# Attention outputs of six groups split by GpSimd, and four attention steps in another order

### What is the reference?

```python
h = tok(x)                                        # 592 tokens x 256
Q, K, V = (heads(layernorm(h) @ W + b) for W, b in (q, k, v))   # 16 heads x 64
attn = softmax(Q @ K.T, axis=-1)                  # within one image, 37 tokens
h = h + (attn @ V) @ Wo + bo
y = experts_top2(layernorm(h))                    # 8 experts, 256 -> 1024 -> 256, gelu
return h + y
```

### What was edited?

For the first six groups (all with the first four pairs of heads) ScalarE copies the product with V unrounded into a new tile, oT_raw. It lies where oT_lo lies: the subtraction overwrites it. GpSimd makes both parts from it, after its two multiplications of the group two steps later: a copy that rounds (oT_hi), then a subtraction (oT_lo). VectorE's subtraction is left out for these groups, and their PSUM bank is free after ScalarE's copy. In steps 2 to 5 TensorE's order becomes scores, product with V, both projection units, transposes (before: scores, unit, product with V, unit, transposes); the first unit uses the second bank of the transposes. VectorE takes both row maxima first and takes a step's second unit in the next step.

```diff
+        oT_raw = sb("oT_raw", [128, PAIRS, TOKENS], f32, r_own[0])
...
+        POOL_SPLITS = len(AT)
+        W_FIRST = range(2, len(AT))
...
         def late_bank(k):
+            if any(EARLY + k == LATE_AT[step, 0] for step in W_FIRST):
+                return bank[E_BANKS[1]]
             return bank[6 if k in (1, 3) else LATE_QK_BANK]
...
                     pool.tensor_tensor(e, e, row_inv[0:n, g % 2, b, :].unsqueeze(2).to_broadcast([n, 4, n]),
                                        ALU.mult).then_inc(norm_ready, 1)
+                if 2 <= g < POOL_SPLITS + 2:
+                    o, a = GROUPS[g - 2]
+                    s, n = AT[a]
+                    raw, hi, lo = (x[:, 4 * o:4 * o + 4, s:s + n] for x in (oT_raw, oT_hi, oT_lo))
+                    pool.wait_ge(oT_ready, g - 1)
+                    pool.tensor_copy(hi, raw).then_inc(oT_hi_ready, 1)
+                    pool.wait_ge(oT_hi_ready, g - 1)
+                    pool.tensor_tensor(lo, raw, hi.bitcast(f32), ALU.subtract).then_inc(oT_split_ready, 1)
...
-                act.activation(oT_hi[:, 4 * o:4 * o + 4, s:s + n],
+                dst = oT_raw if g < POOL_SPLITS else oT_hi
+                act.activation(dst[:, 4 * o:4 * o + 4, s:s + n],
...
             def low_oT(g):
+                if g < POOL_SPLITS:
+                    return
...
+                if step in W_FIRST:
+                    row_max(step, 1)
+                    if step - 1 in W_FIRST:
+                        late_qk(late_unit(step - 1, 1))
+                    late_qk(late_unit(step, 0))
+                    inverse_sums(step, 0)
+                    low_oT(step - 2)
+                    if step + 1 not in W_FIRST:
+                        late_qk(late_unit(step, 1))
+                    copy_eT(step - 1)
+                    inverse_sums(step, 1)
+                    continue
...
                 if before:
-                    pe.wait_ge(oT_lo_ready, before[-1] + 1)
+                    if before[-1] < POOL_SPLITS:
+                        pe.wait_ge(oT_ready, before[-1] + 1)
+                    else:
+                        pe.wait_ge(oT_lo_ready, before[-1] - POOL_SPLITS + 1)
...
-                    pe.wait_ge(oT_lo_ready, len(AT) + (s + n - 1) // W3 + 1)
+                    pe.wait_ge(oT_split_ready, POOL_SPLITS)
+                    pe.wait_ge(oT_lo_ready, (s + n - 1) // W3 + 1)
...
+                if step in W_FIRST:
+                    weigh_v(step - 2)
+                    project_qk(late_unit(step, 0))
+                    project_qk(late_unit(step, 1))
+                    transpose_e(step - 1, (0,))
+                    pe.wait_ge(qk1_ready, late_unit(step, 0) - EARLY + 1)
+                    transpose_e(step - 1, (1,))
+                    continue
...
-                    pe.wait_ge(oT_lo_ready, NG)
+                    pe.wait_ge(oT_lo_ready, NG - POOL_SPLITS)
```

More of the change, by code:

```diff
@@ L201, in build @@
         mask_ready = sem("mask_ready")
+        oT_hi_ready, oT_split_ready = sems("oT_hi_ready oT_split_ready")
         v_grouped, wT_hi_ready, wT_lo_ready, split_hi_ready, split_lo0_ready, split_lo_ready = sems(
```

### What did one profiled run look like?

The page is one execution under the profiler, slowest core; times in us unless marked ns, Lnnn a source line. Parts: engine busy times, 40 slices in busy tenths (PEclk is TensorE's granted clock), DMA queues, the critical chain, the costliest instruction groups (busy, mean ns, idle before and its releaser), DMA issues.

```text
span 180.1 us, 4154 instructions
## 1 busy us (share of the span) xinstructions
PE 173.0 (96%) x1513; PEld 157.7 (88%) x1513; DVE 120.5 (67%) x284; ACT 114.8 (64%) x389; POOL 85.7 (48%) x81
## 2 busy tenths in 40 slices
PE   7999999999999999999999999999999999999990
PEld 2799887899978888888898999979899999999980
DVE  0855685795266788888947779889757556665540
ACT  3155796265589988869958342765946666765720
POOL 1048869797023444446451035205506577485833
PEclk9999999999999999999999999999999999999997
DMA  5999946766700000019411049899119999422112
GB/s 170 391 408 410 372 115 195 169 143 190 278 4 0 0 4 0 7 17 331 165 71 60 0 126 344 284 392 362 36 22 380 242 348 367 112 22 25 22 22 22
DMA packets 17601, 29.84 MB, mean 166 GB/s; under 512 B 1730, under 2 KB 13186, under 8 KB 17489
## 3 DMA queue, kind: packets, MB, share of 16 engines
q1 hardware_dynamic: 16270, 27.88, 46.8%
q0 software_dynamic: 896, 0.79, 3.6%
q10 hardware_dynamic: 416, 0.92, 1.4%
HBM read 25.76 MB, written 1.39 MB: 151 GB/s over the span
## 4 chain that ended last, share of the span: by engine, by line
PE 85%; ACT 5%; DVE 4%; issue 2%; DMA 2%; POOLq 1%; POOL 1%; DVEq 0%; ACTq 0%
PE bank L1362 15%; PE bank L1102 13%; PE bank L1379 11%; PE bank L1206 8%; PE bank L1074 8%; PE bank L1186 4%; ACT e_sb L539 4%; PE bank L1245 4%; PE bank L1169 4%; PE bank L1018 3%; PE bank L1156 3%; PE bank L1109 2%; DMA out<-y_sb,row_at 2%; PE bank L1055 1%; PE bank L1029 1%
## 5 line engine op out<-in xcount | busy, mean ns | idle before, releaser
L392 POOL TENSOR_TENSOR e_sb<-e_sb,row_inv 111x444 f32<-111x444 f32 (+1 forms) x24 | 20.0, 843 | 34.2 <-DVE row_inv L764 34.2
L539 ACT ACTIVATE e_sb<-bank,neg_max 111x111 f32<-111x111 f32 (+1 forms) x96 | 31.7, 359 | 6.4 <-DVE neg_max L745 6.2
L1362 PE MATMUL bank<-xe_sb,w 128*128 128x93 f32 x256 | 29.8, 275 | 0.2 <-issue 0.2
L1362 PEld LDWEIGHTS bank<-xe_sb,w 128*128 128x128 f32 x256 | 29.2, 192 | 0.5 <-issue 0.4
L424 POOL TENSOR_TENSOR w_lo<-w,w_hi 128x1024 fp32r<-128x1024 f32 x8 | 21.2, 2656 | 9.5 <-DVE gate_parts L942 5.9
L611 ACT ACTIVATE w_hi<-w 128x1024 fp32r<-128x1024 f32 x16 | 16.1, 1052 | 9.9 <-PE bank L1379 9.9
L434 POOL DMA_INDIRECT out<-y_sb,row_at x8 | 12.2, 1520 | 20.2 <-DVE y_sb L1003 13.0
L539 ACT ACTIVATION_READ_ACCUMULATOR e_sb<-bank,neg_max 111x1 f32 (+1 forms) x96 | 21.4, 223 | 0.0
L1102 PE MATMUL bank<-lnT_hi,w_hi 128*128 128x296 f32 x64 | 20.7, 324 | 0.2 <-DVE kT_sb L778 0.2
L653 ACT ACTIVATE bank<-bank,b_sb 128x93 f32<-128x93 f32 x64 | 15.8, 314 | 7.3 <-PE bank L1362 7.3
L1102 PE MATMUL bank<-lnT_hi,wqk_lo 128*128 128x296 f32 x64 | 19.2, 299 | 0.0
(11 more groups left out here) (155 smaller groups left out, 439.6 us busy)
## 6 DMA issues: line engine op xcount, KB each, us to landing
w<-w SPq DMA_DIRECT2D x16, 1024.0 KB, 7.5
patches_sb<-patches SPq DMA_DIRECT2D x3, 384.0 KB, 6.1
w_raw<-wv SPq DMA_DIRECT2D x1, 1024.0 KB, 8.7
w_raw<-wq SPq DMA_DIRECT2D x1, 1024.0 KB, 11.5
w_raw<-wk SPq DMA_DIRECT2D x1, 1024.0 KB, 14.9
wo_sb<-wo SPq DMA_DIRECT2D x1, 1024.0 KB, 17.7
wT_sb<-wT ACTq DMA_DIRECT2D x2, 384.0 KB, 4.7
patches_sb<-patches SPq DMA_DIRECT2D x4, 192.0 KB, 5.2
```

What stands on the lines that cost most here:

```text
L392: pool.tensor_tensor(e, e, row_inv[0:n, g % 2, b, :].unsqueeze(2).to_broadcast([n, 4, n]), ALU.mult).then_inc(norm_ready, 1)
L539: act.activation(e_sb[0:n, g % 2, b, j, 0:n], score_bank(g, b)[0:n, j * W3:j * W3 + n], ACT.Exp, bias=neg_max[0:n, g % 2, b, j:j + 1], acc ...
L1362: last = mm(bank[UP_BANKS[i]][:, k * CAP:(k + 1) * CAP], w1_sb[e][:, c, hc * 128:(hc + 1) * 128], xe_sb[:, c, e, :], start=c == 0, stop=c ...
```

### How fast was the old version?

| | |
|---|---|
| time, median of 3 runs | 182.0 us (181.33 to 182.42) |
| profiled execution | 181.97 us, span 180.1 us |
| PE busy | 173.0 us, 96% of the span |
| DVE busy | 120.5 us, 67% |
| ACT busy | 114.8 us, 64% |
| POOL busy | 85.7 us, 48% |
| chain that ended last | PE 85%, ACT 5%, DVE 4%, issue 2%, DMA 2% |

### Did it help?

| | before | after |
|---|---|---|
| time, median | 181.68 us (180.88 to 182.42, 13 runs) | 182.72 us (181.93 to 183.01, 13 runs) |
| span of the profiled execution | 180.1 us | 180.4 us |

A forecast was written before the change was run, and what follows sets the result against it. The prediction took TensorE as the limit in steps 2 to 5, with the product with V's wait for the transposes' copies close behind; -0.9 us and +1.1 us gave 182.1 us, no change that can be told, range 181.0 to 183.1 us.

The forecast's parts named there:

- The price: Last GpSimd split, about 1.9 us, before the multiplication at 84.68 us: the transposes at 85.66 us come about 1.1 us later.
- The gain: Steps 2 to 5, switching between kinds of matrix products: 0.1 to 0.3 us a step, more in the first, 0.9 us in all.
- The new limit behind TensorE: Steps 2 to 5: product with V waits for the transposes' copies, starting about 1.95 us after the transposes; step about 4.6 us.
- VectorE's subtraction off the path: Steps 2 to 5: TensorE is the limit with no idle time, so removing VectorE's subtraction does not shorten the path.
- The sum: Whole kernel: -0.9 us gained in steps 2 to 5, +1.1 us from the last split, no change that can be told.
- the likeliest case: Whole kernel: the same time as before, 182.1 us, chance 0.46, against 0.27 faster and 0.27 slower.
- GpSimd's added work would slow its neighbours: Rival from the experiments: GpSimd's additional 9.5 us cost wherever they stand; ratio stays 1.005 with the split moved; no chance given.

### Why the time came out slower

**The main cause.** GpSimd works in the order of its program. The last of the six splits stands in front of a multiplication that TensorE waits for. It takes 1.7 us, GpSimd had 0.74 us of idle time there, and TensorE's wait grew from 0.30 to 1.22 us, which is 0.92 us. TensorE is dense behind it up to the output projection and beyond, and nothing gives that time back: from the scores of the eleventh step to the end of the span 92.7 us pass before and after. With this split moved three groups later (and the output projection waiting only for the splits of its own tokens), all work kept, the wait was 0.31 us and the kernel took 1.0013 of the time before (0.999 to 1.0035), against 1.005 (1.0035 to 1.0065) with the split in its place.

**The price: right mechanism, slightly too high.** The prediction named this split, this multiplication and this wait, and put the delay at 1.1 us; 0.92 us was measured. It took a split for 1.9 us, by scaling a subtraction and guessing 0.6 to 0.9 us for the rounding copy. The copy took 0.55 us and the subtraction 1.12 us, so the split took 1.7 us.

The Trainium skill, page "GPSIMD Engine Reference", section 4.1 Engine selection, says that GpSimd takes about twice VectorE's time for elementwise operations of two inputs and, roughly, works at line rate with one. The trace agrees on the first: the subtraction of 128x444 elements took 1.12 to 1.16 us on GpSimd and 0.59 to 0.62 us on VectorE, where one operand lay in PSUM. For the second no VectorE copy of the same operands is in these traces; ScalarE's copy of the same shape out of PSUM took 0.55 us, like GpSimd's.

**The gain: right for three steps, wrong for the first.** This is the step that failed. The prediction took 0.1 to 0.3 us for each of steps 2 to 5 and "some more" for step 2, 0.9 us in all; its own limit of 4.6 us a step, against 4.70 us, allowed only 0.1 us. Steps 3 to 5 gained 0.18 us each (14.09 to 13.54 us): two projection units in a row need 1.74 us, where two apart needed 1.01 and 0.92 us. But step 2 lost 0.52 us. There the product with V writes a PSUM bank in which a projection unit still stood; VectorE reads that unit only after a reciprocal that waits for ScalarE's row sums. Before, another unit ran on TensorE in the meantime, so the wait showed as no idle time of TensorE. With that unit moved behind the product, TensorE idled 1.09 us, and the product started 2.03 us after the scores in both kernels. The wait was in the code, and VectorE's timeline before shows the read ending 0.14 us before the product starts; the prediction counted only the copies of the transposes as what the product could wait for. Nor was TensorE without idle time in step 2, as the prediction had it: it idled 0.21 us in front of the second unit, which the change removed. With the new order from step 3 on and the old one in step 2, that step took 4.70 us again, and the ratio to the time before was 1.0032 (1.0008 to 1.0055). Net, the four steps gained 0.03 us instead of 0.9.

**The new limit behind TensorE: in the right place, but hardly felt.** The prediction had the product start 1.95 us after the transposes, because of their copies, and a step of about 4.6 us. It started 1.86 us after them, just behind the copies, and a step took 4.5 us. Yet it followed the scores after 0.97 to 0.99 us, and before the change a unit followed them after 0.96 to 0.97 us: the copies held it back by 0.03 us at most.

**VectorE's subtraction off the path: right, and more than that.** With the splits on GpSimd but TensorE's old order, steps 2 to 5 took 18.78 us against 18.79 us before. With TensorE's new order but the subtraction left on VectorE, steps 3 to 5 took 13.53 us, as short as in the whole change: in steps 3 and 4 of the change VectorE waits 0.66 us for the transposes, and in the kernel with the order alone the subtraction of 0.62 us fits in there; behind step 5 a projection unit stands in front of the next product with V, so a later copy does no harm. The splits on GpSimd thus paid for nothing in these kernels: with them alone the ratio was 1.0067 (1.0044 to 1.0091), with the order alone 1.0009 (0.9984 to 1.0035).

**The sum.** Predicted were -0.9 and +1.1 us, so 0.2 us more and no change that can be told; the trace has -0.03 and +0.92 us, and 0.03 us in step 10. The time, 182.72 us, lay inside the range of 181.0 to 183.1 us, but the likeliest case was too fast by the gain that step 2 took back, and the kernel is slower by an amount that can be told (1.0035 to 1.0065). That the range held it is owed to its width and to the price; the gain in it was right in no more than three steps of four.

**Not the cause.** That GpSimd's added work would slow its neighbours was a rival. With the splits on GpSimd but the old order, steps 3 to 5 took 14.08 us with a split running in each of them, against 14.09 us before. In the change, the two of VectorE's copies of the transposes that run wholly or mostly during a split (at 80.19 and 83.17 us) took 0.62 us each, against 0.62 and 0.61 us before, and moving one split without removing it gave the time back. The Trainium skill, page "GPSIMD Engine Reference", section 1 Specifications, says that GpSimd shares VectorE's SBUF interfaces, with contention for VectorE instructions that use both ports or have two inputs in SBUF. These copies have their only input in PSUM, so their unchanged time neither bears that out nor speaks against it.

### What carries over to other kernels?

Work moved to an idle engine costs what it pushes back in that engine's order: look at the idle time in front of each later instruction that the bottleneck waits for, not at the engine's busy share. Before work is moved out of a gap between two instructions of the bottleneck engine, list every semaphore that the later one waits for, and when each was given; a wait that the moved work covered shows as no idle time of that engine, only in the row of the instruction that ends it, which here ended 0.14 us before the product started. And a subtraction of 0.6 us on an engine that waits 0.66 us in the same stretch was free where it was.

### What did the runs show of the hardware?

GpSimd's rounding copy of 128x444 float32 elements took 0.55 us, less than half of its subtraction of two such tiles (1.12 to 1.16 us). For 128x148 elements they took 0.31 and 0.51 us, so the longer row costs 0.8 ns more for each element of a row in the copy and 2.1 ns in the subtraction ((0.55 - 0.31) / 296 and (1.13 - 0.51) / 296). Two units of six products each took 0.19 us less in a row than apart on TensorE; the first product of a unit that follows another kind of product is followed by the next after 0.24 us, the others after 0.14 us, and the last one in front of a product with V by that after 0.22 us. The two differences of 0.10 and 0.08 us make up the 0.19 us within the rounding of the rows.
